# Attention over a dense 3327-node graph on one Trainium2 core: chunks summed and exponentiated by threes for twos, another order of products

**Profile.** How to read it: one execution, slowest core, us unless ns; L and a number is a source line. 1 busy time by engine, 2 the same in 40 slices (tenths; PEclk the granted TensorE clock), 3 DMA queues, 4 the chain that set the end, 5 groups by cost and what they waited for, 6 DMA issues and landing times. The chain is left out here.

```text
span 10889.0 us, 547322 instructions
## 1 busy us (share of the span) xinstructions
PE 10540.8 (97%) x216535; PEld 6769.1 (62%) x216535; DVE 9711.5 (89%) x10382; ACT 10278.7 (94%) x9250; POOL 8479.5 (78%) x4260
## 2 busy tenths in 40 slices
PE   8749999999999999999999999999999999999998
PEld 6616666666666666666666666666666666666666
DVE  7688999999998999999998999999998999999997
ACT  4359999999999999999999999999999999999996
POOL 4347888888887888888887888888887888888885
PEclk9889999999999999999999999999999999999999
DMA  6582111111112111111112111111112111111113
GB/s 227 173 268 60 42 42 42 42 42 42 42 42 81 42 42 42 42 42 42 42 42 81 42 42 42 42 42 42 42 42 81 42 42 42 42 42 42 42 42 84
DMA packets 579450, 652.53 MB, mean 60 GB/s; under 512 B 172173, under 2 KB 517907, under 8 KB 573523
## 3 DMA queue, kind: packets, MB, share of 16 engines
q1 hardware_dynamic: 576786, 621.07, 20.6%
q0 software_dynamic: 832, 1.71, 0.0%
HBM read 485.17 MB, written 137.18 MB: 57 GB/s over the span
## 5 line engine op out<-in xcount | busy, mean ns | idle before, releaser
L1083 DVE SCALAR_TENSOR_TENSOR at_double<-attention_adj_t,at_score 128x832 f32<-128x832 f32 x9216 | 8938.5, 1016 | 916.7 <-PE at_score L1019 894.5
L999 POOL TENSOR_TENSOR at_single<-at_single,attention_adj_t 128x832 f32<-128x832 f32 x4096 | 8143.1, 1988 | 1823.6 <-ACT at_single L1100 1787.2
L1103 ACT ACTIVATE at_double<-at_double 128x1664 f32<-128x1664 f32 x4608 | 7907.3, 1743 | 15.1 <-DVE at_double L1083 14.8
L1019 PE MATMUL at_score<-at_q,at_k 128*32 128x512 bf16 (+1 forms) x106496 | 7248.4, 349 | 97.4 <-DMA at_v<-v_scratch 53.6
L1019 PEld LDWEIGHTS at_score<-at_q,at_k 128*32 128x32 bf16 x106496 | 3606.8, 145 | 2388.6 <-ACT at_single L1100 871.7
L1035 PE MATMUL at_acc<-at_double,at_v 128*9 128x208 f32 x73728 | 4845.1, 339 | 0.7 <-ACT at_double L1103 0.6
L1100 ACT ACTIVATE at_single<-at_score 128x832 f32<-128x832 f32 x4096 | 4127.6, 1008 | 40.0 <-PE at_score L1019 40.0
L1035 PEld LDWEIGHTS at_acc<-at_double,at_v 128*9 128x9 f32 x73728 | 1870.8, 91 | 898.8 <-issue 2.5
L1035 PE MATMUL at_acc<-at_single,at_v 128*9 128x208 f32 x32768 | 2152.3, 339 | 3.3 <-POOL at_single L999 2.8
L1035 PEld LDWEIGHTS at_acc<-at_single,at_v 128*9 128x9 f32 x32768 | 832.0, 91 | 406.3 <-POOL at_single L999 4.3
L287 POOL TENSOR_TENSOR layer_col_acc<-layer_col_acc,st_a_rows 128x3328 f32<-128x3328 f32 x26 | 189.2, 7278 | 181.9 <-DMA st_a_rows<-in_adj_dram 167.8
(11 more groups left out here) (123 smaller groups left out, 1363.2 us busy)
## 6 DMA issues: line engine op xcount, KB each, us to landing
at_k<-k_parts_scratch SPq DMA_DIRECT2D x1536, 156.0 KB
at_q<-q_parts_scratch SPq DMA_DIRECT2D x4608, 13.0 KB
at_v<-v_scratch SPq DMA_DIRECT2D x512, 112.5 KB
adj_t_scratch<-st_a_t SPq DMA_DIRECT2D x26, 1664.0 KB, 7.6
st_a_rows<-in_adj_dram SPq DMA_DIRECT2D x25, 1663.5 KB, 9.4
attended_scratch<-at_o SPq DMA_DIRECT2D x1920, 7.3 KB
attention_adj_t<-adj_t_scratch SPq DMA_DIRECT2D x12, 2080.0 KB, 13.9
q_parts_scratch<-pr_partsq SPq DMA_DIRECT2D x39, 512.0 KB, 4.6
```

The costliest lines, as they stand in the source:

```text
L999: pool.tensor_tensor(slot(n), slot(n), at[:, plan.chunk[n], :], ALU.mult).then_inc(multiplied, 1)
L1019: last = pe.matmul(score[plan.buffer(n)][32 * t:32 * (t + 1), a:b], keys[:, 32 * t:32 * (t + 1)], q[k][:, a:b], start=True, stop=True, til ...
L1083: dve.scalar_tensor_tensor(out=slot(n), in0=at[:, plan.chunk[n], :], scalar=2.0, in1=score[plan.buffer(n)][:, 0:NB], op0=ALU.mult, op1=ALU ...
L1103: act.activation(doubles[buffer][:], doubles[buffer][:], ACT.Exp).then_inc(exped, 1)
```

**Timings so far.**

| what | value |
|---|---|
| time, median of 3 (lowest to highest) | 10883.0 us (10882.0 to 10885.33) |
| profiled execution: its own time; span | 10890.68 us; 10889.0 us |
| TensorE matmul busy | 10540.8 us (97%) |
| VectorE (DVE) busy | 9711.5 us (89%) |
| ScalarE (ACT) busy | 10278.7 us (94%) |
| GpSimd (POOL) busy | 8479.5 us (78%) |
| granted TensorE clock, mean | 0.991 |

**Reference program.**

```python
N, D, H = 3327, 128, 8
# layer 0: x = x + (A/deg) @ relu(ln(x)) @ W_in + (A.T/deg') @ relu(ln(x)) @ W_out
# layer 1:
h = relu(layernorm(x))
q = (h @ Wq.T).reshape(D, N, H)          # 128 attention heads of width 8
k = (h @ Wk.T).reshape(D, N, H)
v = (h @ Wv.T).reshape(D, N, H)
a = einsum('dnh,dmh->dnm', q, k) * D ** -0.5
a = a + adj + adj
a = softmax(a, axis=2)
out = einsum('dnm,dmh->dnh', a, v)       # 128 x 3327 x 8
x = x + out.reshape(N, H * D) @ Wo.T
```

**Patch.** The 18 summed chunks of a pass go into 6 tiles of 3 chunks (4 tile buffers for 6 of 2 chunks, 12 chunks of SBUF both times). The order of a pass is written out: 3, 1, 1, 3, 1, 3, 1, 1, 3, 1, 3, 1, 3, 1 chunks, where 1 is a product, so that two couples of products are adjacent, behind the first and the third sum. ScalarE may take a product's exponential up to 3 steps ahead of its place in the order (1 before), the values of a product come 1 step late (2 before), and scores run 12 steps ahead of values (9 before).

```diff
-DOUBLES = 6
+SUM_CHUNKS = 12
 SINGLES = 8
 GROUP = 4
 CHUNKS_AT_ONCE = 5
 PRODUCTS = 8
+PATTERN = (3, 1, 1, 3, 1, 3, 1, 1, 3, 1, 3, 1, 3, 1)
...
-    LATE = 2
-    EARLY = 1
+    LATE = 1
+    EARLY = 3
 
     def __init__(self, products):
-        pairs = (C - products) // 2
-        assert 2 * pairs + products == C
-        self.doubles = next(k for k in range(DOUBLES, 0, -1) if GROUP * pairs % k == 0)
-        spread = sorted([((m + 0.5) / pairs, 2) for m in range(pairs)] + [((m + 0.5) / products, 1) for m in range(products)])
+        pattern = PATTERN if products else (2,) * (C // 2)
+        assert sum(pattern) == C and pattern.count(1) == products
+        self.size = max(pattern)
+        sums = len(pattern) - products
+        self.slots = next(k for k in range(SUM_CHUNKS // self.size, 0, -1) if GROUP * sums % k == 0)
         self.n = GROUP * C
         self.units = []
-        for _ in range(GROUP):
-            for _, size in spread:
-                first = sum(map(len, self.units))
-                self.units.append(list(range(first, first + size)))
+        for size in pattern * GROUP:
+            first = sum(map(len, self.units))
+            self.units.append(list(range(first, first + size)))
...
-        doubles = [s.sb(f"double{k}", [P, 2, NB]) for k in range(plan.doubles)]
+        sums = [s.sb(f"sum{k}", [P, plan.size, NB]) for k in range(plan.slots)]
...
-        SCORE_LEAD = 9
+        SCORE_LEAD = 12 if products else 8
...
-                    act.activation(doubles[buffer][:], doubles[buffer][:], ACT.Exp).then_inc(exped, 1)
+                    act.activation(sums[buffer][:], sums[buffer][:], ACT.Exp).then_inc(exped, 1)
```

More of the change, by code:

```diff
@@ L850, in slot @@
         same = [u for u, steps in enumerate(self.units) if (len(steps) == 1) == self.is_product[n]]
-        return self.is_product[n], same.index(self.unit[n]) % (SINGLES if self.is_product[n] else self.doubles), n - self.units[self.unit[n]][0]
+        return self.is_product[n], same.index(self.unit[n]) % (SINGLES if self.is_product[n] else self.slots), n - self.units[self.unit[n]][0]
     def last_like(self, what, n):
@@ L922, in slot @@
             product, buffer, half = plan.slot(n)
-            return (singles if product else doubles)[buffer][:, half, :]
+            return (singles if product else sums)[buffer][:, half, :]
         def runs(eng):
```

**Forecast.** The prediction took ScalarE's exponentials in the attention stage to bound the kernel. Saving 85 to 120 us and losing 10 to 40 us to new gaps, it expected 10,795 us, range 10,735 to 10,910 us.

**Effect.** The edit hardly moved the run time (-0.37%).

The kernel took 10842.3 us (10839.5 to 10845.0) against 10883.0 us (10882.0 to 10885.3) before: a ratio of 0.9963, 95% interval 0.9952 to 0.9973, or 41 us less. The direction was as forecast, the gain less than half of the 88 us forecast.

A forecast was written before the change was run, and what follows sets the result against it.

The forecast's parts named there:

- ScalarE's exponentials: Attention stage: ScalarE has no idle time and sets the pace, 19.34 us a pass; VectorE is busy 17.6 us.
- The saving: ScalarE in attention: 14 instructions a pass for 17 save 0.17 to 0.24 us, 85 to 120 us over 512 passes.
- an instruction's cost beside its elements: ScalarE's 17 instructions share what 26 x 832 columns leave of a 19.34 us pass: 0.055 to 0.08 us each.
- a rate from other stages: ScalarE's time a column, from tiles of 3328 or 3072 columns against 1280: 0.85 and 0.83 ns.
- The couples: Behind a couple of products VectorE waits for a score, twice a pass: 10 to 40 us lost; if chained, about 11,090 us.
- The longer lead: Scores 12 ahead leave 14 steps, 10.3 us, to load a head; loads take 7.9 us to issue, so should fit.

**Why the prediction had the direction right and the size wrong.**

**The main cause.** The change saves 0.35 us of ScalarE, which sets the pace, in each of 512 passes, about 180 us; 0.24 us a pass, about 120 us, are given back at two places in each loop body of four passes, or 104 chunks (steps). There TensorE delivers a product's score late. The first place is the body's first steps: 104 steps don't divide by the three score buffers, so the first two scores of a body need buffers used only two steps before (I call this the turn). The second is 12 steps later, where the back edge of TensorE's loop (the jump to its start) falls ahead of a product's score. Moving the turn to step 70, far from the back edge, with nothing else changed, took the ratio to the kernel before from 0.9963 to 0.9898 (interval 0.9882 to 0.9915), and what ScalarE loses by late starts from 12.5 to 5.4 us a millisecond; of this the part behind the back edge fell from 8.1 to 0.9 us, though the back edge was where it had been. With the turn six steps behind the back edge the ratio was 0.9945 and the loss 10.1 us. So most of the loss comes from the two standing close together.

**What bounds the kernel.** The prediction said ScalarE's exponentials, from a millisecond without idle time. That was right for the kernel before: the starts of ScalarE's instructions fill a pass to within 0.01 us. After the change they fill 19.00 us of 19.23.

**The saving: mis-sized.** The prediction put an instruction's cost beside its elements at 0.055 to 0.08 us and the saving at 85 to 120 us. Measured from start to start, a sum of two costs 1.482 us and a sum of three 2.175 us. So 832 columns cost 0.69 us (0.83 ns a column) and the instruction 0.10 us; where two sums stood next to each other before, once a pass, 0.07 us more went by, and after the change none do. Three instructions and this make 0.35 us a pass. The prediction divided what is left of a pass by all 17 instructions, with a rate from other stages whose error of 2% is as large as the quantity sought. The mean that it sought is 0.08 us, the upper end of its range, but it mixes two kinds: a product costs 0.05 us beside its columns (0.744 us from start to start) and a sum 0.10 us, and the change removes sums only. The starts were in the timeline before. The Trainium skill ("ScalarE: Activation LUTs", "What ACT_TABLE_LOAD costs") states 186 ns and 0.833 ns an element for an ACTIVATE with immediate scale and bias, and that back-to-back ones overlap by about 93 ns. The trace agrees with its 0.83 ns a column, and has 96 ns between the starts of sums for the 93 ns that are left by it. By the Trainium skill's 93 ns three instructions fewer would be an estimate of 143 us over 512 passes.

**The couples: seen, but harmless.** The prediction named as the new gap that the sum behind a couple of products (two next to each other) needs a buffer just left, and gave it 10 to 40 us; its own terms, 85 to 120 us saved and 10 to 40 lost, have their middle at 10,805 us and not at the 10,795 that it gave. VectorE does wait 0.78 us for it behind a couple, in every pass (behind the second couple 0.49 us, with its copy of the accumulator in the gap). ScalarE has its second product to do meanwhile: in the three passes of four that have no turn and no back edge its starts show no excess at all.

**The step that failed: what happens once a body.** The prediction reasoned on one pass, as if all 512 were alike, and so put nothing for the turn and the back edge, which cost about 120 us. That its forecast had the right sign is in part luck: the saving was about 80 us larger than it reckoned, and so was still larger than the loss that it had missed. The turn produces the same wait of VectorE, 0.78 us, but behind a single product, where ScalarE has nothing in hand. TensorE then needs 2.1 us for the three scores (with values between) up to the next product's, and 0.8 us until ScalarE can start, while ScalarE comes back after 2.175 us. The kernel before has the same turn and a back edge too and lost nothing by them in the millisecond read: no start came late, and with its turn moved to step 30 it took 13 us more (ratio 1.0012). There a pass begins and ends with a sum, and VectorE adds the last chunk of one body while TensorE scores the first of the next, with no idle time between; the new order ends a pass with a product, and VectorE waits 0.78 us. The back edge lay ahead of a score of a sum there. VectorE also had more slack: it is busy 17.6 us a pass for ScalarE's 19.34, and after the change 17.5 for 19.00. How much of the difference the slack makes was not tested.

**The longer lead: judged only as a risk.** The prediction saw in scores 12 ahead the shorter time to load a head, and rightly held that it fits: nothing waits for a load in the millisecond after the change. It did not see what the lead is for. With scores 9 ahead and all else as changed the kernel took 11182.0 us, 293 us more than before the change: once in each pass TensorE waited at values for the exponential of a sum of three, 44.4 us in a millisecond, a wait that is absent with 12, where these exponentials end at least 1.07 us early. Threes without the longer lead are a loss of 2.7%.

**What stays open.** The saving less the loss in one millisecond, 0.11 us a pass, would be 56 us for the 41 measured. Over all 512 passes of the two traces the starts add up: the undisturbed distances are 174 us shorter, starts that come 0.1 to 1.2 us late cost 128 us for 8 before, and longer waits, nearly all where a new block of queries begins, 42 us for 33. That leaves 45 us; the two profiled executions differ by 46 (10890.7 and 10845.0 us). With the turn as far from the back edge as tried, 5.4 us a millisecond remain. That the turn costs 4.6 of these follows from where the late starts stand; a schedule with no turn was not run. The share of the back edge alone was not taken away either, only separated from the turn, and why its pause is longer with the turn shortly before it was not found. The two other parts of the change, products' exponentials up to 3 steps ahead and their values 1 step late for 2, were not undone by themselves.

**What to carry to other kernels.**

Measure what an instruction costs on a saturated engine as the distance between starts, by kind and neighbour, and add a period up from those; a period that doesn't add up shows how much is lost, and listing the late starts shows where. When a change takes slack from a schedule, look beyond the regular period for what happens once in a loop body: a ring of buffers whose length doesn't divide the body's steps, and the loop's own branch. A kind of work that covers such a place, here two sums next to each other at the body's border, can be lost by a new order. Bigger pieces on one engine can need the work ahead of it to run further ahead, as here, so try the lead together with the size.

**What the runs showed of the hardware.**

TensorE's pause at its loop's back edge isn't of one size. Between the two scores around it, for 0.70 us elsewhere in a run that waits for nothing, lay 0.87 to 0.89 us before the change, 1.28 to 1.83 us after it, 0.93 to 1.67 us with the turn moved to step 70, and 1.76 to 2.47 us with scores 9 steps ahead. What sets the size was not found. Where the branch falls decides whether it costs anything: the 0.88 us before the change delayed no start of ScalarE.

The engine that a profile names behind a wait can be the wrong one. After the change it names VectorE's add for TensorE's 1.01 us at the back edge, and that add had ended 1.33 us before TensorE went on.
